# First layer's experts worked on pairs of samples, in a two-layer transformer kernel

### Which function is being tuned?

```python
def _L0_ffn_ref(x, Wq, bq, Wk, bk, Wv, bv, Wo, bo, Wg, bg, W1, b1, W2, b2):
    ...
    a = jnp.einsum('bqk,bkh->bqh', attn, v) @ Wo + bo
    x = x + a
    gates = jax.nn.softmax(x @ Wg + bg, axis=-1)
    hmid = jax.nn.relu(jnp.einsum('bsh,ehd->bsed', x, W1) + b1)   # 8 experts, 512 hidden each
    eout = jnp.einsum('bsed,edh->bseh', hmid, W2) + b2
    y = jnp.einsum('bse,bseh->bsh', gates, eout)
    return x + y

# around it, for every sample of the batch:
h = _layernorm(x, axis=-1) * (1 + cb) + sb
x = x + gb * _L0_ffn_ref(h, ...)
```

### What was edited?

The experts of stage B take two samples at once: a product is 512 columns wide (the tokens of both samples), one chunk in each slot, and a pair has 32 slots, which is two steps. The experts begin one step later than before, since they need both samples. The first product goes round three banks (1, 4, 5) instead of two. Each of r_b and hi_b is one activation of 512 columns instead of two of 256. The gates are no longer spread by PE and DVE: PE transposes a sample's 16 columns of gates once, ACT copies the 16 rows out, a transfer stores them in device memory, and transfers from there, broadcast over the 128 partitions, fill G_b, two for each expert of a pair. The scores' scale goes into the activation that makes q (with a pre-scaled bias), and the maximum is negated as it is reduced. The attention's operations keep their order but move to other slots: a consumer that PE feeds sits in the producer's slot, and one that feeds PE two to four slots ahead of it.

The diff, cut to the experts, the gates and the transfers:

```diff
-        SLOTS = E0 * CH // 2
+        PAIRS = B // 2
+        CHUNKS = E0 * CH
+        SLOTS_S = CHUNKS // 2
         b1B, b2B = col(PACK_B, pb, "b1"), col(PACK_B, pb, "b2")
         bgB = col(PACK_B, pb, "bg").unsqueeze(1).to_broadcast([128, NT, E0])
-        r_b = w_ab[:, 0:1024].rearrange("p (a n) -> p a n", a=2)
-        P_b = w_ab[:, 1024:1536].rearrange("p (t n) -> p t n", t=NT)
-        PT_b = w_ab[:, 1536:2048].rearrange("p (c n) -> p c n", c=NT)
-        at_b = w_ab[:, 2048:2304]
-        xpT = w_ab[:, 2304:2816].rearrange("p (a n) -> p a n", a=2)
+        r_b = w_ab[:, 0:1536].rearrange("p (a n) -> p a n", a=3)
...
+        gT_b = w_b[0:NT * E0, 0:256].rearrange("p (a n) -> p a n", a=2)
+        gated_b = w_b[:, 768:1792].rearrange("p (a n) -> p a n", a=2)
         SCALE_B = float(D) ** -0.5
         LAG_B = 5
-        SB = signals("fs y qk_mm qk v_mm v s_mm mx nm ex:2 rc p:2 pt_mm pt av at wo xp xh xl lg_mm lg:3 ex2 gt:3 "
-                     "ge_mm:4 ge:4 h:16 r:16 lo:16 w2:16 gd:8 s:8 x")
+        W2_BEHIND, GATED_BEHIND = 3, 4
+        h_banks = [banks[k] for k in (1, 4, 5)]
...
+        SBP = signals("h:32 r:32 lo:32 w2:32 gd:8 s:8 fs y x", "pair_", batches=PAIRS)
+        g_stored = [sem("g_stored0"), sem("g_stored1")]
+        g_in = [sem("g_in0"), sem("g_in1")]
...
-        def chunks_slot(s, k, back):
-
-
-            lag, j = (3, k - back) if k >= back else (4, k - back + SLOTS)
-            return (s.b(lag), s.p(lag), j) if s.live(lag) else None
...
+        def chunk_at(i, k, behind):
+
+
+            g = (i - 4) * SLOTS_S + k - behind
+            return divmod(g, CHUNKS) if 0 <= g < PAIRS * CHUNKS else (None, None)
+
+        def pair_done(i):
+
+            return (i - 6) // 2 if i % 2 == 0 and 0 <= i - 6 < B else None
...
-                    if k % 4 == 0 and chunks_slot(s, k, 4):
-                        b, p, j = chunks_slot(s, k, 4)
-                        q = j // 4
-                        pe.wait_ge(SB["ge"], SB.n("ge", b * 4 + q))
-                        if q == 0:
-                            pe.wait_ge(SB["gt"], SB.n("gt", b * 3 + 3))
-                        for e in range(2):
-                            for t in range(NT):
-                                src = gates_b[:, p, t, 2 * q + e:2 * q + e + 1].to_broadcast([128, 128])
-                                ins = nc.tensor.transpose(banks[1][:, e * T + t * 128:e * T + (t + 1) * 128], src, ident)
-                        ins.then_inc(SB["ge_mm"], 1)
...
+                n, a, o, r = sample(i), sample(i - 1), sample(i - 2), sample(i - 3)
+                for k in range(SLOTS_S):
+                    if k == 1 and r is not None:
+                        pe.wait_ge(LB["h"], LB.n("h", i))
+                        pe.wait_ge(SB["gt"], SB.n("gt", r * 3 + 3))
+                        nc.tensor.transpose(banks[0][0:NT * E0, 0:128], gates_b[:, r % 2, :], ident)\
+                            .then_inc(SB["gT_mm"], 1)
...
+                    if k == 7 and pair_done(i) is not None:
+                        f = pair_done(i)
+                        pe.wait_ge(SBP["s"], SBP.n("s", f * E0 + E0))
+                        pe.wait_ge(LB["h"], LB.n("h", i))
+                        pe.wait_ge(SB["gT"], SB.n("gT", i - 2))
+                        for c in range(2 * NT):
+                            ins = nc.tensor.transpose(banks[0][:, c * 128:(c + 1) * 128],
+                                                      summed_b[f % 2][:, c * 128:(c + 1) * 128], ident)
+                        ins.then_inc(SBP["fs"], 1)
...
+                    m, c = chunk_at(i, k, 0)
+                    if m is not None:
+                        if c == 0:
+                            pe.wait_ge(SB["xl"], SB.n("xl", 2 * m + 2))
                             pe.wait_ge(split_done, SPLIT_BLOCKS)
-                        pe.wait_ge(SB["r"], SB.n("r", m_ * SLOTS + k - 1))
-                        for c in range(2):
-                            w = slice((2 * k + c) * 128, (2 * k + c + 1) * 128)
-                            ins = product(banks[4 + k % 2][:, c * T:(c + 1) * T], w1_hi[:, w], w1_lo[:, w],
-                                          xp_hi[:, p3, :], xp_lo[:, p3, :], True, True)
-                        ins.then_inc(SB["h"], 1)
-                    if chunks_slot(s, k, 3):
-                        m, _, j = chunks_slot(s, k, 3)
-                        e = j // 2
-                        pe.wait_ge(SB["lo"], SB.n("lo", m * SLOTS + j + 1))
-                        if j == 0:
+                        pe.wait_ge(SBP["r"], SBP.n("r", m * CHUNKS + c - 2))
+                        w = slice(c * 128, (c + 1) * 128)
+                        product(h_banks[(m * CHUNKS + c) % 3][:, :], w1_hi[:, w], w1_lo[:, w],
+                                xp_hi[:, m % 2, :, :].rearrange("p a n -> p (a n)"),
+                                xp_lo[:, m % 2, :, :].rearrange("p a n -> p (a n)"), True, True)\
+                            .then_inc(SBP["h"], 1)
+                    m, c = chunk_at(i, k, W2_BEHIND)
+                    if m is not None:
+                        e = c // CH
+                        pe.wait_ge(SBP["lo"], SBP.n("lo", m * CHUNKS + c + 1))
+                        if c == 0:
                             pe.wait_ge(split_done, 2 * SPLIT_BLOCKS)
-                        if j % 2 == 0:
-                            pe.wait_ge(SB["gd"], SB.n("gd", m * E0 + e - 1))
-                        for c in range(2):
-                            w = slice((2 * j + c) * 128, (2 * j + c + 1) * 128)
-                            x = slice(c * T, (c + 1) * T)
-                            ins = product(banks[6 + e % 2][:, 0:T], w2_hi[:, w], w2_lo[:, w],
-                                          hi_b[:, j % 4, x], lo_b[:, j % 4, x],
-                                          j % 2 == 0 and c == 0, j % 2 == 1 and c == 1)
-                        ins.then_inc(SB["w2"], 1)
-            pipeline(pe, LAG_B, step)
+                        if c % CH == 0:
+                            pe.wait_ge(SBP["gd"], SBP.n("gd", m * E0 + e - 1))
+                        w = slice(c * 128, (c + 1) * 128)
+                        product(banks[6 + e % 2][:, :], w2_hi[:, w], w2_lo[:, w], hi_b[:, c % 4, :], lo_b[:, c % 4, :],
+                                c % CH == 0, c % CH == CH - 1).then_inc(SBP["w2"], 1)
+            for i in range(B + LAG_B):
+                step(i)
...
+                        nc.scalar.activation(qk[:, 0, 0, :], banks[3][:, 0:T], ACT.Identity, bias=bq_scaled,
+                                             scale=SCALE_B)
                         nc.scalar.activation(qk[:, 0, 1, :], banks[3][:, T:2 * T], ACT.Identity,
                                              bias=col(PACK_B, pb, "bk")).then_inc(SB["qk"], 1)
-                    if k == 8 and a is not None:
-                        act.wait_ge(SB["nm"], SB.n("nm", a + 1))
+                    if k == 1 and r is not None:
+                        act.wait_ge(SB["gT_mm"], SB.n("gT_mm", r + 1))
+                        if r >= 2:
+                            act.wait_ge(g_stored[r % 2], r // 2 * 16)
+                        nc.scalar.activation(gT_b[:, r % 2, :], banks[0][0:NT * E0, 0:128], ACT.Copy)\
...
                     if m is not None:
-                        act.wait_ge(SB["h"], SB.n("h", m * SLOTS + k + 1))
-                        act.wait_ge(SB["lo"], SB.n("lo", m * SLOTS + k - 1))
-                        act.wait_ge(SB["w2"], SB.n("w2", m * SLOTS + k - 3))
-                        for c in range(2):
-                            src, x = banks[4 + k % 2][:, c * T:(c + 1) * T], slice(c * T, (c + 1) * T)
-                            bias = b1B[:, 2 * k + c:2 * k + c + 1]
-                            nc.scalar.activation(r_b[:, k % 2, x], src, ACT.Relu, bias=bias)
-                            ins = nc.scalar.activation(hi_b[:, k % 4, x], src, ACT.Relu, bias=bias)
-                        ins.then_inc(SB["r"], 1)
-            pipeline(act, LAG_B, step)
+                        g = m * CHUNKS + c
+                        act.wait_ge(SBP["h"], SBP.n("h", g + 1))
+                        act.wait_ge(SBP["lo"], SBP.n("lo", g - 2))
+                        act.wait_ge(SBP["w2"], SBP.n("w2", g - 3))
+                        bias = b1B[:, c:c + 1]
+                        nc.scalar.activation(r_b[:, g % 3, :], h_banks[g % 3][:, :], ACT.Relu, bias=bias)
+                        nc.scalar.activation(hi_b[:, c % 4, :], h_banks[g % 3][:, :], ACT.Relu, bias=bias)\
+                            .then_inc(SBP["r"], 1)
...
-                        if e % 2 == 0:
-                            q = e // 2
-                            dve.wait_ge(SB["ge_mm"], SB.n("ge_mm", b * 4 + q + 1))
-                            dve.wait_ge(SB["gd"], SB.n("gd", b * E0 + e))
-                            nc.vector.tensor_copy(G_b, banks[1][:, :]).then_inc(SB["ge"], 1)
...
+                    m, c = chunk_at(i, k, GATED_BEHIND)
```

(145 more changed lines are left out.)

185 lines of the change are left out of this document (70 added, 115 removed).

### What did one profiled run look like?

The page is one execution under the profiler, slowest core; times in us unless marked ns, Lnnn a source line. Parts: engine busy times, 40 slices in busy tenths (PEclk is TensorE's granted clock), DMA queues, the critical chain, the costliest instruction groups (busy, mean ns, idle before and its releaser), DMA issues.

```text
span 1435.1 us, 31473 instructions
## 1 busy us (share of the span) xinstructions
PE 1284.8 (90%) x9376; PEld 1121.4 (78%) x9376; DVE 1040.2 (72%) x3073; ACT 998.6 (70%) x2787; POOL 517.0 (36%) x741
## 2 busy tenths in 40 slices
PE   5999996799999999999976889999985899899997
PEld 3777775699999999999974677887774666678886
DVE  4555554577777777777868889998886788676775
ACT  1222222699999999999964777888873888666665
POOL 1333332153233233332345433222225564144555
PEclk8999996799999999999997999999997999999999
DMA  7000000200000000000000000000000000000001
GB/s 269 2 6 5 5 6 4 114 3 3 4 3 2 4 2 2 2 2 5 3 9 23 14 13 8 2 3 7 6 9 27 19 17 9 2 12 12 23 12 30
DMA packets 23643, 25.21 MB, mean 18 GB/s; under 512 B 2016, under 2 KB 22496, under 8 KB 23152
## 3 DMA queue, kind: packets, MB, share of 16 engines
q1 hardware_dynamic: 23536, 23.91, 5.3%
HBM read 21.70 MB, written 2.20 MB: 17 GB/s over the span
## 4 chain that ended last, share of the span: by engine, by line
PE 28%; DVE 12%; issue 6%; ACT 5%; POOL 1%; DVEq 0%; DMA 0%; POOLq 0%; ACTq 0%
PE bank L263 4%; PE bank L1070 4%; PE bank L264 3%; PE bank L1439 3%; PE bank L265 3%; DVE w_d L1566 2%; PE bank L1003 2%; PE bank L1015 1%; DVE st L290 1%; PE bank L1026 1%; ACT w_a L1457 1%; DVE xn L327 1%; PE bank L335 1%; PE bank L1080 1%; DVE w_d L1170 1%
## 5 line engine op out<-in xcount | busy, mean ns | idle before, releaser
L817 ACT ACTIVATE w_ab<-bank,pb 128x256 f32<-128x256 f32 x512 | 259.4, 507 | 17.2 <-PE bank L265 15.4
L908 DVE TENSOR_TENSOR lo_b<-w_ab,hi_b 128x512 fp32r<-128x512 f32 x256 | 185.5, 725 | 111.0 <-ACT hi_b L818 107.8
L818 ACT ACTIVATE hi_b<-bank,pb 128x256 fp32r<-128x256 f32 x512 | 261.8, 511 | 0.0
L925 POOL TENSOR_TENSOR sT<-sT,w_b 128x256 f32<-128x256 f32 x112 | 103.4, 923 | 259.3 <-DVE w_b L843 259.1
L263 PE MATMUL bank<-xp_hi,w_hi 128*128 128x256 f32 x512 | 167.4, 327 | 6.7 <-ACT hi_b L818 6.0
L311 POOL TENSOR_TENSOR ve<-mv,epsilons 128x2 f32<-128x2 f32 x128 | 34.2, 267 | 325.5 <-DVE mv L294 325.3
L263 PE MATMUL bank<-hi_b,w_hi 128*128 128x256 f32 x512 | 143.3, 280 | 0.3 <-DVE lo_b L908 0.3
L265 PE MATMUL bank<-xp_hi,w_lo 128*128 128x256 f32 x512 | 143.3, 280 | 0.0
L264 PE MATMUL bank<-xp_lo,w_hi 128*128 128x256 f32 x512 | 143.2, 280 | 0.0
L265 PE MATMUL bank<-hi_b,w_lo 128*128 128x256 f32 x512 | 142.9, 279 | 0.0
L264 PE MATMUL bank<-lo_b,w_hi 128*128 128x256 f32 x512 | 142.9, 279 | 0.0
(11 more groups left out here) (246 smaller groups left out, 3764.9 us busy)
## 6 DMA issues: line engine op xcount, KB each, us to landing
pw<-in_pw SPq DMA_DIRECT2D x1, 4096.0 KB, 15.1
gate<-modrow SPq DMA_DIRECT2D x64, 64.0 KB, 2.8
modb<-modrow SPq DMA_DIRECT2D x32, 128.0 KB, 2.9
X<-in_x SPq DMA_DIRECT2D x4, 512.0 KB, 10.8
out<-X SPq DMA_DIRECT2D x8, 256.0 KB, 2.7
pd<-in_pd SPq DMA_DIRECT2D x1, 1993.0 KB, 10.0
pa<-in_pa SPq DMA_DIRECT2D x1, 1921.5 KB, 10.1
pc<-in_pc SPq DMA_DIRECT2D x2, 773.5 KB, 5.1
```

What stands on the lines that cost most here:

```text
L817: nc.scalar.activation(r_b[:, k % 2, x], src, ACT.Relu, bias=bias)
L818: ins = nc.scalar.activation(hi_b[:, k % 4, x], src, ACT.Relu, bias=bias)
L908: nc.vector.tensor_tensor(out=lo_b[:, k % 4, :], in0=r_b[:, k % 2, :], in1=hi_b[:, k % 4, :].bitcast(fp32), op=ALU.subtract).then_inc(SB[" ...
L925: nc.gpsimd.tensor_tensor(out=sT[:, p, :], in0=sT[:, p, :], in1=gated_b[:, e % 2, :], op=ALU.add).then_inc(SB["s"], 1)
```

### How fast was the old version?

| | before |
|---|---|
| time, median of 3 (lowest to highest) | 1434.1 us (1430.96 to 1435.7) |
| profiled execution, time | 1437.04 us |
| profiled execution, span | 1435.1 us |
| busy share of the span PE / PEld / DVE / ACT / POOL | 90% / 78% / 72% / 70% / 36% |
| mean granted TensorE clock | 0.96 |
| 400 to 600 us (inside stage B): busy PE / DVE / ACT / POOL | 196.4 / 151.0 / 182.2 / 60.5 us of 200 |
| 720 to 1435 us: busy PE / DVE / ACT / POOL | 620.6 / 566.3 / 515.1 / 294.4 us of 715 |

### Faster or slower?

Faster: a run takes 2.4% less time than it did.

| | before | after |
|---|---|---|
| time, median (lowest to highest), same chip | 1433.86 us (1430.96 to 1435.7) | 1398.34 us (1398.0 to 1403.28) |
| ratio of the times, 95% interval | | 0.976 (0.9736 to 0.9784) |
| span of the profiled execution | 1435.1 us | 1401.4 us |
| start of stage B to its first expert chunk | 18.6 us | 32.4 us |
| first to last expert chunk | 470.1 us | 420.9 us |

A forecast was written before the change was run, and what follows sets the result against it. The prediction took TensorE to bound stage B and summed 1434 - 30 (experts) + 10 (later start) - 4 (attention leaving) + 2 (longer end) = 1412 us, between 1396 and 1428 us.

The forecast's parts named there:

- TensorE bounds the first layer's experts, so only what leaves TensorE counts: Stage B: TensorE busy 196.4 of 200 us, a sample takes 30.0 us; fewer ACT and DVE instructions only shorten waits.
- The gates' transposes cost 1.4 us a sample, and the transfers run beside the work: Stage B: spreading gates costs TensorE 0.36 us for two experts, four times a sample; 1.4 us go, transfers run alongside.
- Wider matmuls bring TensorE 0.1 us a sample: Stage B's expert products: a sample's 192 narrow matmuls cost 22.4 us, its share of the wide ones 22.3.
- ACT's lead, the third bank and the new places of the attention's links save an estimated 0.4 us a sample: Stage B: these were to take away part of TensorE's waits, an estimated 0.4 us a sample.
- The experts start a step later, 10 us; one sample's attention leaves their steps, -4 us; the end is 2 us longer: Stage B: a step without experts adds 10.0 us, about 4 us come back, the pair's ending is about 2 us longer.
- the first term: Stage B's steps with experts: 0.1 + 1.4 + 0.4 = 1.9 us saved a sample, 30 us over 16 samples.
- The feared other side: Stage B: late gate transfers or an in-order wait stalling TensorE, 3 us in each of 16 steps, ending at about 1460 us.

### Why was the prediction right?

The prediction was 1412 us, between 1396 and 1428 us, and faster. Measured were 1398.3 us against 1433.9 us, faster by 35.5 us: the direction and the range were right, with the time near the range's lower end and 14 us from its middle. Of its steps some were right and others were sized wrongly.

**TensorE bounds the first layer's experts, so only what leaves TensorE counts: right.** One sample takes 27.1 us instead of 30.0, and from the first to the last chunk of the experts 420.9 us instead of 470.1. ACT lost 65 us of busy time; with ACT's activations cut back to 256 columns alone, ACT was busy 196.9 of 200 us and only 1.9 us of this stretch came back.

**The gates' transposes cost 1.4 us a sample, and the transfers run beside the work: right, and the main cause of the gain.** With two banks for the first product, the kernel took 1402.8 us with the gate transfers and 1430.4 us with the gates spread by TensorE again: 24 us by the ratios of the two, of 35.5 gained, and 25.9 us in the steps with experts, of 49.2. From before to after, the starts of TensorE's instructions give 22.3 us over 16 samples, 1.40 us a sample. The sum left out what comes with them: the first product matmul behind the transposes started its successor after 0.20 us instead of 0.12. There are 64 fewer first matmuls of that kind now, as many as there were groups of gate transposes, and that took another 6.6 us away. The 128 transfers took 4.0 us each in the middle and no instruction of VectorE waited for one.

**Wider matmuls bring TensorE 0.1 us a sample: too small.** The two distances of 0.70 us on which the step rests give 22.4 us for the narrow and 22.4 us for the wide ones, so its 0.1 us was rounding. By the mean pace of the starts over the stretch, 0.1177 and 0.2331 us, it is 0.23 us. With the products' matmuls narrow again in the pair kernel, the experts took 8.5 us longer, 0.53 us a sample, and the narrow ones then started 0.1197 us apart.

**ACT's lead, the third bank and the new places of the attention's links save an estimated 0.4 us a sample: this is the term that was mis-sized.** TensorE's waits fell by 13.2 us, 0.83 us a sample. More than half of it, 7.2 us, is one wait: behind the router's four small matmuls TensorE started its next product after 0.87 us before and after 0.36 us now. It is a wait for ACT to empty a bank, and the profile lists it among the waits; the estimate passed over it. The hardware loop of two steps, which the change also wrote out, was not in the sum: the kernel before with its loop written out is 2.4 us faster, and its waits are 2.8 us shorter.

Which of the three remedies did it has no single answer, and that is shown. Taken away one at a time, the third bank cost 0.4 us of the time from the first to the last chunk of the experts, the wide activations 1.9 us, the new slots 1.9 us (and 2.3 us gained ahead of the experts, so nothing in all). With all three away together, and TensorE's gates in both kernels, the stretch grew from 447.2 to 473.3 us, 26.1 us, and the time from 1430.4 to 1450.3 us. All three give TensorE slack against ACT, and in these runs it needed no more than was left when one of them was gone. Which pairs of them would do was not tried. The 26.1 us are what the waits cost in the pair schedule; in the kernel before, laid out for its own slots, the waits that went were 13.2 us, of which 2.8 us went with the loop. How the rest divides among the three is not shown.

**The experts start a step later, 10 us; one sample's attention leaves their steps, -4 us; the end is 2 us longer: the first too small, the others about right.** The stretch from the start of the stage to the first chunk grew by 13.8 us, from 18.6 to 32.4 us. The added step costs 9.8 us, as predicted. The part up to the first hT grew from 7.5 to 10.1 us, wholly at the lower clock (0.5) in both kernels; five kernels with the new slots have 10.0 to 10.1 us there and four with the old slots 7.3 to 7.5 us, so the slots did it. Another step grew from 10.0 to 11.5 us, of which 3.2 and 7.2 us lay at the lower clock; how much the slots and how much the clock did there is not separated. The attention's share of TensorE's time among the experts fell from 47.3 to 43.2 us: the 4 us came back. The end grew by 1.1 us.

In one line: predicted were -30 us for the steps with experts, -4 for the attention that leaves them, +10 for the later start and +2 for the end; measured were -45.1, -4.1, +13.8 and +1.1. The miss lies in the first term: 1.9 us a sample were predicted, and the starts of TensorE's instructions give 1.40 for the gate transposes, 0.41 for the first matmuls behind another kind, 0.83 for the waits and 0.23 for width, 2.87 in all.

The feared other side, late gate transfers or an in-order wait in every step, did not come. But pairs by themselves are no gain: with pairs, wide matmuls and unrolled steps, and with two banks, TensorE's gates, narrow activations and the old slots, the kernel took 1450.3 us, 16 us slower than before. From its first to its last expert chunk it took as long as the kernel before (473.3 against 470.1 us), and it paid for the longer start.

### What carries over to other kernels?

Where one engine is the bound, moving whole instructions off it (here 16 transposes a sample into transfers that nobody waits for) pays one for one, and a little more where each group of them broke into a stream of other matmuls; making its instructions wider paid little here (3.7 us by the pace, 8.5 us when it was taken back).

Waits of the bounding engine for its neighbour are worth counting from the starts of its instructions before a change, since the mean durations hide them. Slack has several sources (another bank, fewer instructions on the neighbour, a longer distance between producer and consumer), and taking one away shows nothing while the others still suffice: undo them together before calling any of them useless.

Work on groups of samples fills later. Count every step of the fill at the length that it has alone, not at the length of a full step, and look at the granted clock there: here it was at the lower level for 17 of the 32 us.

### What did the runs show of the hardware?

Matmuls of 256 and 512 columns, each with its own weight load, start 0.1177 and 0.2331 us apart in the mean at the full clock, in the kernels before and after. Two narrow ones cost 2.3 ns more than one wide one, and a column costs (233.1 - 117.7) / 256 = 0.45 ns. The Trainium skill, in "TensorE: Matmul & The Clock Gate", section "Back-to-back issue gap", has columns / 2.4 + 2.5 ns for an isolated matmul, which is 109 and 216 ns: the fixed cost is close to these traces, the cost of a column here is 8% higher. The same section's 131 ns for streams of weight loads and matmuls of 512 columns was not reached here. With the products' matmuls narrow again in the pair kernel, they started 0.1197 us apart; what slows them by 1.7% is open.

The first product matmul (high and low halves of float32) behind matmuls of another kind starts its successor late. At 256 columns it is 0.20 us behind matmuls of 128 columns and 0.31 us behind matmuls of 256, in place of 0.12; at 512 columns 0.32 and 0.42 us, in place of 0.23. So it is 0.09 or 0.19 us more at either width.

An activation of 256 columns out of a bank starts 0.36 us behind the one before, one of 512 columns 0.57 to 0.59 us. So halving the count of ACT's instructions took 4 x 0.357 - (0.585 + 0.570) = 0.27 us from each chunk of a pair.

GpSimd's add of 128x512 took 1.26 us at its shortest and 1.79 us in the middle in stage B. The tile summed_b of the kernel after (duration min/median/max, first and last start):

```profile
L950 POOL TENSOR_TENSOR summed_b<-summed_b,w_b x56: 1261/1790/1814, 301.5 to 706.3; 128x512 f32<-128x512 f32 x56
```

The Trainium skill, in "SBUF — State Buffer", section "Who interferes with whom", says that a VectorE instruction with two SBUF inputs and a GpSimd instruction that reads SBUF contend. VectorE's lo_b is such an instruction and runs in every slot; that it is what lengthened the add was not tested here, and GpSimd is not near any limit.
